# Self-attention: one value product for two sequences, on probabilities padded to 64x64

## The edit

`side` is 1 on the partitions of the even sequences of a tile (0 and 2) and 0 on the others, with its complement beside it. Two ScalarE copies a tile write `pT` times each of them into `pT2`, so that a pair of sequences becomes one 64x64 block with zeros off its diagonal. A matmul then takes 64 rows and 64 columns: one per head and pair of sequences, 32 a tile instead of 64. `O` now has a bank for each pair of sequences and half of the heads, and the copies out of it are permuted.

```diff
+        side = sc.sb("side", [P, 2])
+        pT2 = sc.sb("pT2", [P, RT, AH, 2, SQ])
...
-        O = sc.pb("O", [P, SPG, BLK])
+        O = sc.pb("O", [P, 4, BLK])
...
+        def turned(half, i):
+            return turnedT[:, half, (i // 2) * 2 * BLK:(i // 2 + 1) * 2 * BLK].rearrange("p (o x n k) -> p x n o k", o=2, x=2, k=SQ)[:, i % 2]
+        def outputs(i):
+            return O[:, i, :].rearrange("p (n o k) -> p n o k", o=2, k=SQ)
...
+                ch.link(pool.tensor_tensor(side[:, 0:1], pf[:, 0:1], pf[:, 1:2], ALU.add))
+                ch.link(pool.tensor_tensor(side[:, 0:1], side[:, 0:1], pf[:, 4:5], ALU.add))
+                ch.link(pool.tensor_tensor(side[:, 0:1], side[:, 0:1], pf[:, 5:6], ALU.add))
+                ch.link(pool.tensor_scalar(side[:, 1:2], side[:, 0:1], -1.0, 1.0, ALU.mult, ALU.add))
...
                 def mix(t):
-                    pe.wait_ge(pT_ready, t + 1)
+                    pe.wait_ge(padded, 2 * (t + 1))
...
                     for n in range(AH):
                         at = (n % 8 // 2) * 4 + 2 * (n // 8) + n % 2
-                        for a in range(SPG):
-                            r = slice(a * SQ, (a + 1) * SQ)
-                            mm = pe.matmul(O[32 * g:32 * g + 32, a, n * SQ:(n + 1) * SQ], vz[r, t, n, :], pT[r, t % RT, at, :],
-                                           start=(t % 2 == 0 and n == 0), stop=(t % 2 == 1 and n == AH - 1))
+                        for d in range(2):
+                            r = slice(2 * d * SQ, 2 * (d + 1) * SQ)
+                            mm = pe.matmul(O[32 * g:32 * g + 32, 2 * d + n // 8, n % 8 * 2 * SQ:(n % 8 + 1) * 2 * SQ], vz[r, t, n, :],
+                                           pT2[r, t % RT, at, :, :].rearrange("p o k -> p (o k)"),
+                                           start=(t % 2 == 0 and n % 8 == 0), stop=(t % 2 == 1 and n % 8 == 7))
...
+                def pad(t):
+                    act.wait_ge(pT_ready, t + 1)
+                    if t >= RT:
+                        act.wait_ge(o_ready, (t - RT + 1) * 2)
+                    for o in range(2):
+                        act.activation(pT2[:, t % RT, :, o, :], pT[:, t % RT, :, :], ACT.Copy, scale=side[:, o:o + 1]).then_inc(padded, 1)
+                act.wait_ge(par_step, 11)
...
-                for t in range(NBLK - 1, NT):
-                    exponent(t)
+                pad(0)
+                for t in range(NBLK - 1, NT + 2):
+                    if t < NT:
+                        exponent(t)
+                    pad(t - 2)
                     if t == HALF + LAG:
-                        act.wait_ge(o_ready, HALF * SPG)
-                        for a in range(SPG):
-                            act.activation(turnedT[:, 0, a * BLK:(a + 1) * BLK], O[:, a, :], ACT.Copy).then_inc(half_out, 1)
+                        act.wait_ge(o_ready, HALF * 2)
+                        for i in range(4):
+                            act.activation(turned(0, i), outputs(i), ACT.Copy).then_inc(half_out, 1)
```

More of the change, by code:

```diff
@@ L2927, in self_attention @@
         pT_ready = sc.sem("pT_ready")
+        padded = sc.sem("padded")
         o_ready = sc.sem("o_ready")
@@ L2966, in _ @@
                 ch.link(pool.tensor_scalar(par[:, 1:2], par[:, 0:1], -1.0, 1.0, ALU.mult, ALU.add))
-                assert ch.n == 7
+                ch.link(pool.tensor_tensor(side[:, 0:1], pf[:, 0:1], pf[:, 1:2], ALU.add))
+                ch.link(pool.tensor_tensor(side[:, 0:1], side[:, 0:1], pf[:, 4:5], ALU.add))
+                ch.link(pool.tensor_tensor(side[:, 0:1], side[:, 0:1], pf[:, 5:6], ALU.add))
+                ch.link(pool.tensor_scalar(side[:, 1:2], side[:, 0:1], -1.0, 1.0, ALU.mult, ALU.add))
+                assert ch.n == 11
                 for b in range(NBLK):
@@ L3041, in mix @@
                     if t == HALF:
-                        pe.wait_ge(half_out, SPG)
+                        pe.wait_ge(half_out, 4)
                     g = (t % HALF) // 2
@@ L3068, in _ @@
                 for t in range(NT):
[L3069 to L3076, removed]
+                    if t % (2 * TPB) == 0:
+                        pe.wait_ge(last_out_a, t // (2 * TPB) + 1)
+                        pe.wait_ge(last_out_v, t // (2 * TPB) + 1)
                     if t % 2 == 0 and t >= 8:
@@ L3116, in _ @@
                     values_out(b)
-                for t in range(NBLK - 1, NT):
-                    exponent(t)
-                    if t == HALF + LAG:
-                        act.wait_ge(o_ready, HALF * SPG)
-                        for a in range(SPG):
-                            act.activation(turnedT[:, 0, a * BLK:(a + 1) * BLK], O[:, a, :], ACT.Copy).then_inc(half_out, 1)
-                act.wait_ge(o_ready, NT * SPG)
-                for a in (0, 2):
-                    act.activation(turnedT[:, 1, a * BLK:(a + 1) * BLK], O[:, a, :], ACT.Copy).then_inc(last_out_a, 1)
+                pad(0)
[3 more added lines that the diff above has]
+                    pad(t - 2)
+                    if t == HALF + LAG:
+                        act.wait_ge(o_ready, HALF * 2)
+                        for i in range(4):
+                            act.activation(turned(0, i), outputs(i), ACT.Copy).then_inc(half_out, 1)
+                act.wait_ge(o_ready, NT * 2)
+                for i in (0, 2):
+                    act.activation(turned(1, i), outputs(i), ACT.Copy).then_inc(last_out_a, 1)
             @block.vector
@@ L3156, in softmax @@
                         if u >= RT:
-                            dve.wait_ge(o_ready, (u - RT + 1) * SPG)
+                            dve.wait_ge(padded, (u - RT + 1) * 2)
                         dve.transpose(pT[:, u % RT, :, :], e[:, u % RE, :, :]).then_inc(pT_ready, 1)
@@ L3166, in _ @@
                     softmax(t)
-                dve.wait_ge(o_ready, NT * SPG)
-                for a in (1, 3):
-                    dve.tensor_copy(turnedT[:, 1, a * BLK:(a + 1) * BLK], O[:, a, :]).then_inc(last_out_v, 1)
+                dve.wait_ge(o_ready, NT * 2)
+                for i in (1, 3):
+                    dve.tensor_copy(turned(1, i), outputs(i)).then_inc(last_out_v, 1)
                 dve.wait_ge(biased, NT)
```

## The computation

```python
def _L1_attn_ref(query, key, value, Wqkv, Wproj, bproj):
    ...                                   # mixed = query @ Wqkv.T, split into q, k, v per head
    attn = jnp.einsum('gqd,gkd->gqk', q, k) * norm      # g: sequence and head, q and k: 32 tokens
    attn = jax.nn.softmax(attn, axis=-1)
    ctx = jnp.einsum('gqk,gkd->gqd', attn, v)
    ...
    out = ctx @ Wproj.T + bproj
```

## The kernel as it stood

| what | value |
|---|---|
| median of three runs | 2763.22 us (2762.61 to 2764.52) |
| the profiled execution's own time | 2770.36 us |
| its span | 2768.6 us |
| TensorE busy | 2218.8 us, 80% of the span |
| self-attention loop, first to last matmul of `mix` | 2399.9 to 2486.2 us |
| DMA queue q8, instruction: packets, MB | 133, 2.18 |
| DMA queue q8 in 2420 to 2445 us: packets, MB | 6, 0.10 |

### One profiled run, no edit

One profiled execution on the slowest core, in us unless ns is written; L12 is line 12 of the kernel. 1 busy time (PEld: TensorE's weight loads), 2 busy tenths in 40 slices (PEclk: granted clock), 3 DMA queues, 4 the chain that ended last, 5 costly groups with the idle time before them and its releaser, 6 DMA issues. The chain is left out here.

```text
span 2768.6 us, 69948 instructions
## 1 busy us (share of the span) xinstructions
PE 2218.8 (80%) x27686; PEld 1811.3 (65%) x27686; DVE 1553.0 (56%) x3199; ACT 1053.9 (38%) x2328; POOL 731.3 (26%) x708
## 2 busy tenths in 40 slices
PE   3899999999999996677664659963999997854795
PEld 2788888888888873444542537743999996543573
DVE  4676776777676665465455623344556554446624
ACT  1565555666555563133031013321444443212032
POOL 1222222222222223110011553321333333211432
PEclk7999999999999998677576779986999998857897
DMA  4100000000000000000004623342222221005234
GB/s 143 32 16 16 21 20 16 20 20 16 16 21 20 16 9 23 4 2 2 4 3 174 184 89 100 105 136 80 66 68 65 64 64 38 2 4 179 80 104 139
DMA packets 100372, 150.87 MB, mean 54 GB/s; under 512 B 16186, under 2 KB 68328, under 8 KB 97770
## 3 DMA queue, kind: packets, MB, share of 16 engines
q1 hardware_dynamic: 88746, 122.09, 15.4%
q0 software_dynamic: 10752, 25.25, 2.5%
q10 hardware_dynamic: 704, 1.05, 0.2%
HBM read 103.01 MB, written 49.47 MB: 55 GB/s over the span
## 5 line engine op out<-in xcount | busy, mean ns | idle before, releaser
L395 POOL TENSOR_TENSOR xm_cxl<-xm_cx,xm_cxh 128x512 fp32r<-128x512 f32 x64 | 81.8, 1279 | 655.1 <-ACT xm_cxh L567 655.1
L429 PE MATMUL xm_KA<-xa_wkvh,xm_cxh 128*128 128x512 f32 x512 | 212.1, 414 | 17.4 <-POOL xm_cxl L395 16.3
L628 ACT ACTIVATE xm_pr<-xm_sm,xm_neg 128x257 f32<-128x257 f32 x256 | 128.9, 505 | 216.6 <-DVE xm_neg L725 216.6
L429 PE MATMUL xm_KA<-xa_wkvh,xm_cxl 128*128 128x512 f32 x512 | 203.0, 397 | 0.0
L429 PE MATMUL xm_KA<-xa_wkvl,xm_cxh 128*128 128x512 f32 x512 | 202.9, 396 | 0.0
L2585 POOL TENSOR_TENSOR lm_cxl<-lm_cx,lm_cxh 128x512 fp32r<-128x512 f32 x64 | 82.6, 1291 | 255.3 <-DVE lm_cxh L2803 255.3
L764 DVE TENSOR_TENSOR xm_oT<-xm_S,xa_bv 128x512 f32<-128x512 f32 x64 | 44.3, 692 | 152.7 <-PE xm_S L539 152.7
L539 PE MATMUL xm_S<-xm_pT,xm_V 128*128 128x128 f32 x1024 | 128.2, 279 | 0.0
L390 POOL TENSOR_TENSOR xm_krs<-xm_kss,main_neg_half 128x8 f32<-128x8 f32 x64 | 104.8, 1638 | 80.6 <-DVE xm_kss L669 80.6
L539 PEld LDWEIGHTS xm_S<-xm_pT,xm_V 128*128 128x128 f32 x1024 | 120.4, 193 | 5.2 <-issue 5.2
L429 PEld LDWEIGHTS xm_KA<-xa_wkvh,xm_cxh 128*128 128x128 f32 x512 | 97.0, 189 | 40.5 <-POOL xm_cxl L395 16.5
(11 more groups left out here) (465 smaller groups left out, 6281.3 us busy)
## 6 DMA issues: line engine op xcount, KB each, us to landing
dram_f_rows<-r_blank SPq DMA_DIRECT2D x16, 1028.0 KB, 11.6
q_xg<-dram_f_rows SPq DMA_DIRECT2D x128, 128.5 KB, 2.2
xm_cx<-in_ctxT SPq DMA_DIRECT2D x64, 256.0 KB, 2.7
lm_cx<-in_ctxT SPq DMA_DIRECT2D x64, 256.0 KB, 3.2
lm_v<-dram_la_v_last SPq DMA_DIRECT2D x64, 136.0 KB, 3.3
r_w<-in_f_W SPq DMA_DIRECT2D x6, 1408.0 KB
q_back<-dram_f_outs SPq DMA_DIRECT2D x16, 512.0 KB, 4.4
q_back<-dram_f_outs SPq DMA_DIRECT2D x16, 256.0 KB, 4.0
```

The source lines that it names most:

```text
L395: pool.tensor_tensor(cxl[k][:, :, :], cx[k][:, :, :], cxh[k].bitcast(F32)[:, :, :], ALU.subtract).then_inc(cx_cut, 1)
L429: mm = pe.matmul(out, a, b, start=(i == 0), stop=(i == len(flat) - 1))
L628: act.activation(pr[:, j, :], sm[:, j, :], ACT.Exp, bias=neg[:, j:j + 1], accum_out=tot[:, j:j + 1]).then_inc(exp_out, 1)
```

## Measured

The edit saved 0.81% of the run time.

| what | before | after |
|---|---|---|
| median | 2762.91 us, 4 runs | 2740.38 us, 4 runs (2735.05 to 2742.51) |
| ratio, 95% interval | | 0.9919 (0.9902 to 0.9936) |
| profiled execution's own time, span | 2770.36, 2768.6 us | 2742.51, 2740.7 us |
| self-attention loop, first matmul of `mix` to the copies of `O` | 86.6 us | 60.7 us |
| wait for the emptied banks at `mix(8)` | 4.6 us | 6.7 us |

What follows compares the result with a forecast made beforehand. The prediction took TensorE, with gaps for instruction fetch, to bound the self-attention loop. 14 us off the loop less 4 us for the padding copies made 10 us off, so 2753 us, range 2738 to 2768.

Steps and rivals of the forecast that it cites:

- TensorE bounds the loop, and its gaps are the fetch of instructions: Self-attention loop: VectorE busy 7.93 of 15 us, ScalarE 1.89; TensorE idle 26.9 + 9.8 us of "issue", read as instruction fetch.
- By record count the loop goes from 82 to 52 us: Self-attention loop without the 4.6 us wait: records fall from 2816 to 1792, so time falls from about 82 to 52 us.
- A wider matmul streams longer in two row groups: 3.4 to 4.2 us a tile at half clock, half of it at full clock: Value product: 32 more columns cost a record 65 ns, two row groups replace four; 4.0 us a tile now.
- The lower bound: Value product at half clock: 3.4 us a tile, from about 107 ns a record in each of two groups.
- So at half clock the gain is nearly nothing: Value product at clock 0.5: 3.4 to 4.2 us a tile against 4.0 us now, so nearly no gain.
- So the clock will be mixed, and 14 us come off the loop: Self-attention loop: fewer gaps give a mixed clock; 14 us off, between nearly nothing at 0.5 and near 20 at full clock.
- The discount for streaming: Value product: longer streaming of wider matmuls cuts the record-count gain (82 to 52 us) to 14 us at mixed clock.
- The copies are hidden while a tile takes over 4.4 us, but add 2.5 us at the half and 1.3 us at the end: Two padding copies of 0.63 us a tile: hidden in the tiles, about 2.5 us on the emptied-banks wait, 1.3 at the last tile.
- 2753 us, 10 off: Whole program: 14 - 4 = 10 us off, 2753 us, range 2738 to 2768; faster 0.63, same 0.22, slower 0.15.
- The feared end: Value product: clock stays 0.5, two 64-row groups run serially with weight loads, 4.5 us a tile, 2774 us; slower 0.15.

## Looking back

### Why the direction was right and the size was not

**The main cause of the gain is the number of TensorE's instructions in the self-attention loop.** Before, the loop had 2816 pairs of LDWEIGHTS and MATMUL records; the change leaves 1792. Every version measured takes 3.73 to 3.86 us for 128 pairs once the half-way wait is off (TensorE waits there for ScalarE to empty the four banks of `O`), with matmuls of 16, 32 or 64 columns, of 32 or 64 rows, at granted clocks from 0.51 to 0.94. The loop went from 86.6 to 60.7 us, which is 25.9 of the 27.9 us between the two profiled executions; the medians are 22.5 us apart (2762.91 to 2740.38). The trace before is of an execution 7.5 us above its median, so the loop's share of the 22.5 us is not known to better than a few us.

Four further kernels stand behind this, all run on a chip on which the kernel before takes 2772.91 us. With the changed kernel's matmuls split in two, so that only the count went back, the whole gain was gone (2776.08 us, ratio 1.0009). With the old matmuls streaming half as many columns, nothing changed (2773.26 us, ratio 1.0002). With half of the old value products left out, the loop fell to 57.6 us and the time to 2743.57 us (ratio 0.9895). With the changed kernel's padding copies left out, the loop was 57.7 us in place of 60.7 and the time 2743.19 us (ratio 0.9890).

In the changed kernel two limits lie side by side. Value product, scores, VectorE's work and the two padding copies form a closed chain of 7.45 us for two tiles, 3.73 a tile, and TensorE waits only for the copies; with the copies left out the tile still took 3.68 us, against 3.70 with them, held by gaps of "issue". Before, a tile took about 5.6 us, and there only the instructions held it.

The DMA queue of instructions moved 22 packets in the loop before (2816 / 128 = 22) and 14 after (1792 / 128 = 14); over the whole program it lost 8 packets, 133 to 125, and 1024 / 128 is 8. The two other kernels with the old count also have 133 packets in the program, the two with the new count 125. Nor is it a fixed cost of each instruction: before, 128 value products alone came in 1.92 us, 15 ns a pair, and then TensorE stood for 1.6 to 1.9 us. 2.18 MB in 133 packets is 16.4 KB each, and the gaps come after each 128 pairs, so 256 instructions. The Trainium skill, "Advanced Engine Details and Errata", section "ISA Cache", gives a cache line of 16 KB, 256 instructions. This trace agrees with both numbers. What sets the 3.8 us of one packet, a latency or a rate, was not tried.

The prediction, point by point:

- *TensorE bounds the loop, and its gaps are the fetch of instructions.* Right, as above.
- *By record count the loop goes from 82 to 52 us.* Right within 2 us: less the half-way wait it went from 82.0 to 54.0.
- *A wider matmul streams longer in two row groups: 3.4 to 4.2 us a tile at half clock, half of it at full clock.* Right: the one value product that ran at clock 0.50 took 3.63 us, those at 1.00 took 1.98. The lower bound stood on 107 ns a record, for which no row was given; 3.63 us is 113 ns (32 records in each of two groups).
- *So at half clock the gain is nearly nothing.* Too low, as far as one tile shows: with its scores the slow tile took 4.59 us (2433.90 to 2438.49), 1.0 less than a tile before. The step set the value product alone against 4.0 us and left out the 9.8 us of "issue" before the scores.
- *So the clock will be mixed, and 14 us come off the loop.* This step failed. The clock was 1.00 from 2400 to 2425 us and 0.92 over the loop, in spite of gaps of about 1 us in each tile. The array then needs 1.98 + 0.85 = 2.8 us of a tile of 3.7, and the count sets the time. Less the half-way wait 28.0 us came off the loop (82.0 to 54.0), in place of 14; with the longer wait counted it was 25.9, in place of 10. The discount for streaming was taken as a mean over two clocks, where it comes into force only if the array takes longer than the delivery of a tile's instructions.
- *The copies are hidden while a tile takes over 4.4 us, but add 2.5 us at the half and 1.3 us at the end.* Half right: the wait at the half grew by 2.1 us, and the loop lost 3.0 in all to the padding. But the tile fell to 3.7 us, below that condition, a copy took 0.71 us and not 0.63, and TensorE does wait for the copies, 12.3 us in 12 waits. They cost no more than the 3.0 because the next instructions arrive no sooner: without the copies the tile stays as long, with gaps of mostly 0.6 to 0.9 us of "issue" in their place.
- *2753 us, 10 off.* The time of 2740.38 us lies in the range, 2.4 us above its lower end of 2738; the saving is twice what was said, so it was the width of the range that held it. A gain outside the loop was left out: the last projection began at clock 1.00 in place of 0.50 and took 14.05 us in place of 15.84, though only 0.6 us of it is left at the end of the program.

The feared end, that the clock stays at 0.5 and the value product takes 4.5 us, did not come about. A changed kernel held at half clock was not run, so what the discount would then be worth is known only from one slow tile here and one without the padding copies (3.62 + 1.08 us): by them the array would need 3.63 + 1.10 = 4.7 us a tile, more than the 3.7 of delivery, and the array and not the count would set the time. Why the clock stayed high was not shown either.

### What to carry to other kernels

Where many small matmuls follow each other and the idle time before them is "issue", divide the loop's time by its record pairs: if the gaps stand at equal numbers of instructions and their spacing ignores the clock and the width of the matmuls, the count of instructions is the bound. Then fewer and wider matmuls pay, even when half of what they multiply is zero, as long as the array stays under the time that their instructions take to arrive. A new wait in such a loop is not yet a cost: ask what would have held the engine anyway.

### What was not expected of the hardware

- The granted clock does not follow the delivery bound. The changed kernel with its value products split in two had the gaps and, less the half-way wait, the loop time of before (82.2 us against 82.0), at clock 0.81 in place of 0.53; the old kernel with half its value products had the new loop time at clock 0.55. The kernels of each pair differ in the rows (64 against 32) and, in the first, in the padding copies; what kept the clock high was not separated.
- 64 score records of 32x32 with 64 columns took 0.85 us at clock 1.00, 13.3 ns each, where one record lasts 232 ns in the loop's mean: they go to sixteen parts of the array, and many were under way at once. The loop's mean over all instructions, 3.8 us for 128 pairs, is 30 ns a pair.
- Inside the bursts at clock 0.5, the value products went at the same rate with 16 columns (102 records in 1.90 us) as with 32 (102 in 1.92 us). So not even the bursts got shorter with half the streaming. These are timelines of the kernel with half the columns:

```profile
2464.28 1.90 PE L3048 MATMUL sa_O<-sa_pT,sa_vz 32*32 32x16 f32 x102
```

and of the kernel before:

```profile
2460.34 1.92 PE L3048 MATMUL sa_O<-sa_pT,sa_vz 32*32 32x32 f32 x102
```
